# Column planes of a grid sampler stored and broadcast as int8 codes instead of bf16

### Which function is being tuned?

```python
def _L1_conv_ref(x, W_ref, b_ref, W_ws, b_ws):
    off = jax.lax.conv_general_dilated(x, W_ref, (1, 1), ((P, P), (P, P)), dimension_numbers=('NCHW', 'OIHW', 'NCHW')) + b_ref[None, :, None, None]
    off = off.transpose(0, 2, 3, 1).reshape(B, Hh, Ww, Cc, M, 2)
    center = K // 2
    sym = 2.0 * center - off
    zeros = jnp.zeros((B, Hh, Ww, Cc, 1, 2), x.dtype)
    offs = jnp.concatenate([off, zeros, sym], axis=-2)
    gh = jnp.linspace(0.0, 1.0, Hh)
    gw = jnp.linspace(0.0, 1.0, Ww)
    base = jnp.stack(jnp.broadcast_arrays(gh[:, None], gw[None, :]), axis=-1)
    coords = offs + base[None, :, :, None, None, :]
    samp = _grid_sample_zeros(x, coords[..., 0], coords[..., 1])
    scr = samp.transpose(3, 4, 0, 1, 2).reshape(B, Hh, Ww, Cc, KE)
    out = jnp.einsum('bhwck,ck->bhwc', scr, W_ws) + b_ws
    return out.transpose(0, 3, 1, 2) + x
...
    x = _L0_conv_ref(x, ...)
    x = _L1_conv_ref(x, L1_conv_W_ref, L1_conv_b_ref, L1_conv_W_ws, L1_conv_b_ws)
    x = _L2_conv_ref(x, L2_conv_w1, L2_conv_b1, L2_conv_w2, L2_conv_b2)
    x = _L3_conv_ref(x, L3_conv_w1, L3_conv_b1, L3_conv_w2, L3_conv_b2)
```

### Which lines change?

The two column planes are no longer stored as bf16. After VectorE has made the odd plane, a new GpSimd operation per unit limits both planes of the unit (128 x 1024 elements) to plus and minus 100 and writes them as int8. ScalarE stores the three distance parts and the int8 codes by separate DMAs, and waits for the codes. The broadcast loads of the sampling stage read the int8 tensor, into int8 tiles; VectorE's comparison reads them as they are.

```diff
--- before.py
+++ after.py
@@ -1134,6 +1134,8 @@
 CHUNKS = PIX // COLS
 
 WHOLE = 1.5 * 2 ** 23
+BEYOND = 100.0
+INT8 = mybir.dt.int8
 
 
 def offset_planes(nc, attended, w_ref, b_ref, first_row, pick_base, own_rows, own, own_images, coords, ready, ins):
@@ -1155,7 +1157,7 @@
         ROWS_OF_UNIT = COLS // SIDE
         RING = 4
         SLOTS, IN_SLOTS = 2, 2
-        STORES, SHARED = 16 * (SPANS + 2), 16 * 2 * PHASES
+        STORES, SHARED = 16 * (2 * SPANS + 2), 16 * 2 * PHASES
         CONSTS = 16 * 5
         CLEARED = len(ready.cleared)
 
@@ -1174,6 +1176,7 @@
             "across_dist", "pick_dist", "at", "rounded", "apart", "rest"))
         edge_rest = sb("edge_rest", [FULL, SIDE])
         out = [sb(f"out{s}", [FULL, PLANES, PHASE_PIX], BF16) for s in range(SLOTS)]
+        codes = [sb(f"codes{s}", [FULL, PARITIES, PHASE_PIX], INT8) for s in range(SLOTS)]
         share_out = [sb(f"share_out{s}", [FULL, PHASE_PIX]) for s in range(SLOTS)]
         edge_out = [sb(f"edge_out{s}", [FULL, PARTS, SIDE], BF16) for s in range(SLOTS)]
         raw = [[ctx.enter_context(nc.psum_tensor(f"off_raw{s}{k}", [FULL, COLS], F32)) for k in range(2)]
@@ -1185,6 +1188,7 @@
         conv_done, side_done, first_done, first_dist_done = sem("conv_done"), sem("side_done"), sem("first_done"), sem("first_dist_done")
         across_done, at_done, rounded_done = sem("across_done"), sem("at_done"), sem("rounded_done")
         even_done, apart_done, odd_done, share_done = sem("even_done"), sem("apart_done"), sem("odd_done"), sem("share_done")
+        codes_done = sem("codes_done")
         part1_done, rest_done, part2_done, part3_done = sem("part1_done"), sem("rest_done"), sem("part2_done"), sem("part3_done")
         edge_link, edge_done = sem("edge_link"), sem("edge_done")
         stored, shared = ([sem(f"{n}{s}") for s in range(SLOTS)] for n in ("stored", "shared"))
@@ -1312,12 +1316,14 @@
             def store(g):
                 s, b = g % SLOTS, g * IMAGES
                 act.wait_ge(part3_done, (g + 1) * UNITS)
-                act.wait_ge(odd_done, (g + 1) * UNITS)
+                act.wait_ge(codes_done, (g + 1) * UNITS)
                 act.wait_ge(edge_done, g + 1)
                 images = slice(b, b + IMAGES)
                 for h in range(SPANS):
                     act.dma_start(coords.planes[:, h, images].rearrange("v b f (r x) -> (b f r) v x", r=PHASES),
-                                  out[s][:, 0:SIGN_AT, h * COLS:(h + 1) * COLS]).then_inc(stored[s], 16)
+                                  out[s][:, 0:PARTS, h * COLS:(h + 1) * COLS]).then_inc(stored[s], 16)
+                    act.dma_start(coords.codes[:, h, images].rearrange("t b f (r x) -> (b f r) t x", r=PHASES),
+                                  codes[s][:, :, h * COLS:(h + 1) * COLS]).then_inc(stored[s], 16)
                 for a, lines in enumerate((out[s][0:FULL:PHASES, 0:PARTS, 0:SIDE], edge_out[s][0:FULL:PHASES])):
                     act.dma_start(coords.edges[a, :, images].rearrange("v b f x -> (b f) v x"), lines).then_inc(stored[s], 16)
 
@@ -1443,9 +1449,16 @@
                 pool.wait_ge(rest_done, n + 1)
                 pool.tensor_scalar(out[slot(n)][:, 1, cols(n)], rest[n % 2][:], 0.0, None, ALU.add).then_inc(part2_done, 1)
 
-            for n in range(TOTAL + 1):
-                if n:
+            def code(n):
+                pool.wait_ge(odd_done, n + 1)
+                pool.tensor_scalar(codes[slot(n)][:, :, cols(n)], out[slot(n)][:, PICKS_AT:SIGN_AT, cols(n)], -BEYOND, BEYOND,
+                                   ALU.max, ALU.min).then_inc(codes_done, 1)
+
+            for n in range(TOTAL + 2):
+                if 1 <= n <= TOTAL:
                     part2(n - 1)
+                if n > 1:
+                    code(n - 2)
                 if n < TOTAL and n % UNITS == 0:
                     edge(n // UNITS)
 
@@ -1488,7 +1501,8 @@
 
 
     def __init__(self, dram):
-        self.planes = dram("planes", (SIGN_AT, SPANS, BATCH, FIELDS, SPAN_PIX), BF16)
+        self.planes = dram("planes", (PARTS, SPANS, BATCH, FIELDS, SPAN_PIX), BF16)
+        self.codes = dram("codes", (PARITIES, SPANS, BATCH, FIELDS, SPAN_PIX), INT8)
         self.edges = dram("edges", (2, PARTS, BATCH, FIELDS, SIDE), BF16)
         self.signs = dram("signs", (BATCH, FIELDS, PIX), BF16)
         self.shares = dram("shares", (BATCH, FIELDS, PIX))
@@ -1503,7 +1517,7 @@
 
         FULL = nc.NUM_PARTITIONS
         self.coords = [sb(f"coords{t}", [FULL, LOADED, SPAN_PIX], BF16) for t in range(FIELD // LOADED)]
-        self.picks = [sb(f"picks{t}", [FULL, PAIR, LOADED, SPAN_PIX], BF16) for t in range(FIELD // LOADED)]
+        self.picks = [sb(f"picks{t}", [FULL, PAIR, LOADED, SPAN_PIX], INT8) for t in range(FIELD // LOADED)]
 
         self.spread = sb("spread", [FULL, 2, FULL], BF16)
         self.fold = sb("fold", [FULL, FOLD_GROUPS, QUARTER])
@@ -1551,7 +1565,7 @@
         fields = slice(c * FIELD + t * LOADED, c * FIELD + (t + 1) * LOADED)
         columns = SIDE // PARITIES
         return [(self.picks[t][h * SIDE + v * columns:h * SIDE + (v + 1) * columns],
-                 at.planes[PICKS_AT + v, h, b, fields].unsqueeze(0).broadcast_to([columns, PAIR, LOADED, SPAN_PIX]))
+                 at.codes[v, h, b, fields].unsqueeze(0).broadcast_to([columns, PAIR, LOADED, SPAN_PIX]))
                 for h in range(SPANS) for v in range(PARITIES)]
 
     def edges_of(self, q, at):
```

### Where does the old version spend its time?

The page is one execution under the profiler, slowest core; times in us unless marked ns, Lnnn a source line. Parts: engine busy times, 40 slices in busy tenths (PEclk is TensorE's granted clock), DMA queues, the critical chain, the costliest instruction groups (busy, mean ns, idle before and its releaser), DMA issues. The chain is left out here.

```text
span 2976.8 us, 40749 instructions; the slowest of 8 cores (2953.2 to 2976.8 us)
## 1 busy us (share of the span) xinstructions
PE 2546.9 (86%) x15312; PEld 1178.8 (40%) x15312; DVE 1599.1 (54%) x2565; ACT 952.3 (32%) x1864; POOL 816.3 (27%) x839
## 2 busy tenths in 40 slices
PE   3699999996998999677755449999999989898879
PEld 2588888884784444233321112222222222222122
DVE  7355666664550100445553347777777667676652
ACT  6322222222122232000002235555555545454420
POOL 3211111110101000000011235555555555555541
PEclk9999999997998999889977779999999999999999
DMA  3111111121636988788957967677676767676631
GB/s 114 26 36 36 36 36 36 36 64 57 214 124 179 291 289 285 231 267 272 279 157 176 182 157 154 150 158 157 149 159 152 154 143 156 145 148 145 144 86 49
DMA packets 196842, 434.12 MB, mean 146 GB/s; under 512 B 42036, under 2 KB 133704, under 8 KB 173352
## 3 DMA queue, kind: packets, MB, share of 16 engines
q10 hardware_dynamic: 41056, 213.08, 29.5%
q1 hardware_dynamic: 148424, 196.18, 23.9%
q0 software_dynamic: 7168, 22.26, 2.2%
HBM read 371.46 MB, written 55.79 MB: 144 GB/s over the span
## 5 line engine op out<-in xcount | busy, mean ns | idle before, releaser
L1966 DVE SCALAR_TENSOR_TENSOR smp_picked<-ready_picks,ready_column,smp_line 128x512 f32<-128x512 bf16 x1024 | 706.2, 744 | 271.6 <-PE smp_line L1854 264.3
L1915 ACT ACTIVATE smp_away<-smp_t 128x512 int32<-128x512 f32 x1024 | 556.1, 595 | 483.1 <-PE smp_t L1815 483.1
L2034 POOL TENSOR_SCALAR smp_near<-smp_away 128x1024 f32<-128x1024 int32 (+1 forms) x544 | 548.2, 1008 | 497.3 <-ACT smp_away L1915 463.7
L1854 PE MATMUL smp_line<-smp_near,smp_columns 64*64 64x512 f32 x4096 | 561.8, 619 | 12.2 <-DVE smp_picked L1966 11.7
L294 PE MATMUL att_proj<-feats_coarse,att_w_coarse 128*128 128x512 f32 x768 | 306.1, 399 | 19.0 <-POOL att_w_fine L480 19.0
L296 PE MATMUL att_proj<-feats_fine,att_w_coarse 128*128 128x512 f32 x768 | 300.2, 391 | 0.0
L295 PE MATMUL att_proj<-feats_coarse,att_w_fine 128*128 128x512 f32 x768 | 299.8, 390 | 0.0
L1864 PE MATMUL smp_value_ps<-smp_picked,ready_fold 128*32 128x512 f32 x2048 | 277.0, 613 | 1.0 <-DVE smp_picked L1966 1.0
L1815 PE MATMUL smp_t<-ready_coords,ready_spread 64*128 64x512 bf16 x1024 | 201.9, 391 | 75.9 <-PEq L37 39.9
L1815 PEld LDWEIGHTS smp_t<-ready_coords,ready_spread 64*128 64x128 bf16 x1024 | 49.4, 93 | 499.3 <-ACT smp_away L1915 353.7
L881 PE MATMUL win_v_ps<-win_slots,win_x_t 128*128 128x512 f32 x512 | 226.7, 596 | 5.5 <-ACT win_x_t L921 3.1
(11 more groups left out here) (218 smaller groups left out, 2643.4 us busy)
## 6 DMA issues: line engine op xcount, KB each, us to landing
ready_picks<-planes ACTq DMA_DIRECT2D x248, 512.0 KB, 8.0
win_slots<-in_Wv_w_dram SPq DMA_DIRECT2D x64, 1024.0 KB
exp_w<-in_Wout_w_dram ACTq DMA_DIRECT2D x16, 2048.0 KB
window_w<-in_Wout_w_dram ACTq DMA_DIRECT2D x14, 2048.0 KB
planes<-off_out ACTq DMA_DIRECT2D x16, 640.0 KB, 10.4
attended<-exp_y SPq DMA_DIRECT2D x16, 528.0 KB, 14.0
off_x_in<-attended SPq DMA_DIRECT2D x8, 1056.0 KB
ln_x<-in_tokens_dram SPq DMA_DIRECT2D x16, 512.0 KB
```

The source lines that it names most:

```text
L1854: last = pe.matmul(lines[i][half * SIDE:(half + 1) * SIDE, :], columns[slot][d, :], by[d, half, :], start=True, stop=True)
L1915: act.activation(to[:, half, :], t[:], ACT.Abs, scale=ONE).then_inc(away_done, 1)
L1966: dve.scalar_tensor_tensor(picked[(PAIR * tile + i) % (2 * GROUP)][:].rearrange("p (r x) -> p r x", r=PHASES), picks[m // LOADED][:, i, m ...
L2034: pool.tensor_scalar(to, by, -1.0 / ONE, 1.0, ALU.mult, ALU.add).then_inc(near_done, 1)
```

### How long did it take before?

| what | value |
|---|---|
| median of 3 runs | 2987.26 us (2980.3 to 3093.34) |
| profiled execution | 2978.61 us |
| its span (slowest core) | 2976.8 us |
| PE busy | 2546.9 us (86%) |
| DVE busy | 1599.1 us (54%) |
| ACT busy | 952.3 us (32%) |
| POOL busy | 816.3 us (27%) |
| `ready_picks<-planes` loads | 248 of 512.0 KB on ScalarE's queue, 8.0 us to landing |
| `planes<-off_out` stores | 16 of 640.0 KB, 10.4 us to landing |
| pick (L1966, DVE) | 1024 of 744 ns, 706.2 us |
| DMA traffic | 434.12 MB, mean 146 GB/s |

### Faster or slower?

The kernel now needs 0.57% less time.

The changed kernel takes 2975.57 us (median of 10 runs), the kernel before 2992.88 us in the same comparison: the ratio is 0.9943, with a 95% interval of 0.9916 to 0.9971. Some executions of either kernel are slowed by a lower TensorE clock on one die; medians are of all runs, while the ratios, and the times of experiments without a ratio, leave the slowed ones out. Experiments without a ratio are judged by the stages of their profiled execution.

A forecast was written before the change was run, and what follows sets the result against it. TensorE was taken to bound sampling, where 32 us were counted of 35 (27 of idle, 8 of clock); the offsets stage counted zero. From 2987 us it predicted 2953 us, range 2932 to 2978.

The forecast's parts named there:

- TensorE sets the pace of sampling: Sampling stage: TensorE busy 648.84 of 670 us from 1770 to 2440 us, 389.34 of 430 us after; VectorE has slack.
- the late coordinate rows: Sampling after 2440 us: TensorE waits 34.0 us in 8 waits; halving the broadcasts sharing the DMA engines should close most.
- the size of that gain: Sampling's second stretch: 27 us less idle and 8 us from a clock of 0.99; 32 of these 35 us counted.
- half the bytes bring nothing before that: Sampling from 1770 to 2440 us: broadcast loads are off the path while TensorE runs full, so no gain there.
- the offsets stage was counted as zero: Offsets stage: smaller stores worth 3 us or so, last store delayed 2 to 3 us, an extra store issue; counted zero.
- the sentence that only the last GpSimd operation delays a store: Offsets stage: of 16 added GpSimd operations, against 136.6 us idle, only the last delays the last store, by 2 to 3 us.
- the operation: New GpSimd step in the offsets stage: 16 operations, twice the size of one taking 1.6 us, 26 to 51 us in all.
- the pick: VectorE's pick in the sampling stage: VectorE has slack (301.51 of 430 us busy), so a same-priced pick moves nothing.
- the stores: Offsets stage: stores shrink from 640 to 512 KB a group beside 1.5 MB of loads, worth 3 us or so.
- The feared way to a slower kernel: Both stages: rows late by their own queue, dearer int8 picks, stores delayed 2 us a group; about 3000 us, no separate chance.
- late rows by their own queue: Sampling, one condition of the about 3000 us case: coordinate rows are late because of their own queue; no separate size or chance.
- a dearer pick: Sampling, one condition of the about 3000 us case: picks cost VectorE more from int8; no separate size or chance.

### Why was the prediction right in the sampling stage and wrong in the offsets stage?

The forecast was 2953 us from 2987 us, 34 us faster; the kernel came out at 2975.57 us against 2992.88 us, 17 us faster (ratio 0.9943, 0.9916 to 0.9971). The time lies in the forecast range of 2932 to 2978 us, and within 2% as was thought likeliest, but the gain is half of the one forecast. That the time fell into the range is in part luck: a cost of 37.0 us that had been put at nothing met a gain that was larger than forecast.

**The main cause of the measured outcome** is two large terms that nearly cancel: the sampling stage got 42.3 us shorter (1084.1 to 1041.8 us), because half the bytes on the DMA engines let the coordinate rows arrive in time, and the offsets stage got 37.0 us longer (211.3 to 248.3 us), because two GpSimd operations of 3.7 us each stand ahead of the store of every group of 4 images, and with two output slots these delays add up (stage lengths are means of the 8 cores in one profiled execution of each kernel; these leave 5 us, and where the rest of the 17 us lies is not settled). With that operation moved to VectorE, where it takes 0.71 us, the offsets stage took 203.0 us and the kernel 2938.32 us (ratio 0.9794). With the operation alone added to the kernel before, its result stored by nobody, the stage took 256.9 us and the kernel 3050.38 us (ratio 1.0165).

**Right: TensorE sets the pace of sampling, and the late coordinate rows are what the smaller broadcasts repair.** The waits fell from 28.7 us per core to none. With every broadcast but those of the first pair issued twice, so that the bytes were those of before, the stage was back at 1082.2 us and the waits at 20.0 us. Their number doubled with it, but it had been the same before and after the change, 248. The Trainium skill, page "DMA: Bandwidth & Descriptors", section "Queues, rings and completion order", says that each DMA engine takes turns between its queues packet by packet; the trace agrees in that rows on the sync engine's queue were late only with the full bytes of broadcasts on ScalarE's queue, and no run here shows the turns themselves.

**Too small: the size of that gain.** The forecast took 32 us. On core 3 the parts are the waits for coordinate rows (34.0 us), waits for picks (11.7 down to 5.9, so 5.8 us) and shorter matmuls in the three large groups (1.3 + 4.7 + 4.2 = 10.2 us, by a clock that rose from 0.97 to 1.00 in the late stretch). Together 50.0 us, and the stage of that core got 49.8 us shorter. The forecast had assumed that some of the waits and a clock of 0.99 would remain. It had also placed all 34.0 us of waits behind 2440 us and said that half the bytes bring nothing before that. That was wrong: 10.3 us of them, in 3 waits, lay before 2440 us and 23.7 us behind, and from 1860 to 2440 us TensorE ran 4664 matmuls after the change for 4544.

**Wrong: the offsets stage was counted as zero.** The step that failed was the sentence that only the last GpSimd operation delays a store. It compared the operation's total (26 to 51 us) with GpSimd's idle time (136.6 us), and idle time says nothing of where the operation stands. ScalarE begins each group with `off_first_sign`, its first sign. It may not write the signs of a group until the store of two groups earlier has landed, and it issued that store just before. So whatever delays a store delays the next signs, the next units, and the next store. From a group's first sign to the next store, that of the group before, it was 9.16 us before and 16.66 us after; the difference is the two operations of a group, 3.78 and 3.63 us. ScalarE's waits for stores grew from 46.0 us in 4 waits to 138.1 us in 6. From the first sign of the second group to that of the last, six turns of this chain, it took 148.3 us before and 186.0 after: 37.7 us, the whole loss. Six times 7.5 us would be 45 us; the two turns in which TensorE had waited for its images before did not get longer (39.2 and 32.0 us before, 34.0 and 26.9 after, core 3), and two others got longer by far more than 7.5 us (24.5 to 42.1 and 17.3 to 33.1), which was not taken apart. A third output slot, with every instruction kept, brought the six turns to 155.3 us and the stage to 217.6 us. The delay of the last store, the only one that the prediction saw, cost nothing against the kernel before (44.7 us from the last group's first sign to the first pick, 43.8 after), but 8.2 us against the codes on VectorE (35.5).

**Also mis-sized: the operation.** It was put at 1.6 to 3.2 us from a GpSimd operation of half its size; it takes 3.70 us, 59.2 us in all.

**Right: the pick. Too small: the stores.** The pick takes 744 ns from int8 as from bf16. The smaller stores were given 3 us, as 512 KB for 640 a group. That is one of a group's two stores of planes; a group's go from 1280 to 1024 KB. With the operation on VectorE the stage was 8 us shorter than before, to which smaller first loads of column planes may have added. The feared way to a slower kernel, at about 3000 us, had the right element (GpSimd delays each group's store), but sized at 2 us a group where it was 7.5 us; its two other conditions, late rows by their own queue and a dearer pick, did not hold.

### What carries over to other kernels?

Before work is put on an idle engine, ask which wait its end releases and whether that wait closes a ring: with two slots, and the store of a group issued only when the next has begun, a delay ahead of a store was paid turn by turn, although the engine had much idle time. Here a third slot gave most of it back, and the faster engine gave back all. Halving a transfer that nobody waits for can pay, if a small load that the busiest engine does wait for shares the DMA engines with it. When a change has a part that gains and a part that costs, measure the stages apart: the total of 17 us hid a gain of 42 and a loss of 37.

### What did the runs show of the hardware that was not expected?

- The limiting to int8 of 128x1024 elements from bf16 took 3703 ns on GpSimd and 714 ns on VectorE. On the same GpSimd a multiply and add of as many elements from int32 to f32 took 1045 ns. The Trainium skill, page "GPSIMD Engine Reference", section "4.1 Engine selection", calls GpSimd roughly line-rate for operations of one input; for this one the measurement says 5.2 times VectorE's time. Which of the kinds of data or the max and min makes it slow was not tried.
- While the GpSimd operation ran, VectorE's `off_at`, with two inputs in SBUF, took 1.52 us; its mean rose from 696 to 1064 ns, and was 696 ns with the codes on VectorE. The Trainium skill, page "GPSIMD Engine Reference", section "1. Specifications", names contention with VectorE instructions that have two SBUF inputs. The trace agrees for this operation, but not for another with two inputs in SBUF: `off_rest` ran beside the same GpSimd operation in 0.68 us, its time without it. It is not the main cost: with three slots that mean was still 1063 ns, and the stage was down to 217.6 us.
- In all three kernels with broadcasts of half the bytes, nearly every core had the same sampling stage, 1041 to 1043 us (two cores of 24 up to 1046.3), where the others spread from 1069 to 1103 us.
